# Both ends of a rotary attention stage: early stack loads and ScalarE casts for the first batch, routing of the last batch by halves

### What does this kernel compute?

```python
def attn0(z, W_qkv):                       # 16 heads of 8, plain softmax, n = 1024
    qkv = einsum('bnd,ed->bne', z, W_qkv).reshape(b, n, 16, 3, 8).transpose(3, 0, 2, 1, 4)
    A = softmax(einsum('bhnd,bhmd->bhnm', q, kk) / sqrt(8), axis=-1)
    return einsum('bhnm,bhmd->bhnd', A, v).transpose(0, 2, 1, 3).reshape(b, n, D)

def ffn0(x, w_gate, w_up, w_down):         # fp4_linear rounds rows and weights to FP4 in blocks of 16
    h = silu(fp4_linear(x, w_gate)) * fp4_linear(x, w_up)
    return fp4_linear(h, w_down)

def attn1(x, w_qkv, w_out, b_out):         # rotary, causal; the denominator has neither
    q, k, v = split(x @ w_qkv.T, 3, axis=-1)          # 16 heads of 8
    q_rot, k_rot = rotate(q), rotate(k)
    num = exp(einsum('bhqd,bhkd->bhqk', q_rot, k_rot) / sqrt(8))
    den = sum(exp(einsum('bhqd,bhkd->bhqk', q, k) / sqrt(8)), axis=-1, keepdims=True)
    y = einsum('bhqk,bhkd->bhqd', where(causal, num / den, 0), v)
    return y.transpose(0, 2, 1, 3).reshape(b, c, d) @ w_out.T + b_out

def ffn1(x, router_w, w1, w2, bias):       # 8 experts, top 2, capacity 512 per expert and choice
    scores = softmax(xf @ router_w)
    weights, experts = top_k(scores, 2)
    out = sum over k of dispatch(xf, experts[:, k], w1, w2, 512) * weights[:, k]   # gelu(x w1) w2
    return out + bias

x = L0_attn_z                               # (4, 1024, 128) f32
x = x + attn0(layernorm(x), W_qkv)
x = x + ffn0(layernorm(x), w_gate, w_up, w_down)
x = x + attn1(layernorm(x), w_qkv, w_out, b_out)
x = x + ffn1(layernorm(x), router_w, w1, w2, bias)
```

### Which lines change?

For batch 0: the up-products no longer wait in the schedule for all gates; the layer norm ahead of the projections is done for each half of 512 tokens; ScalarE makes the first part of plain units and the second part of all eight units; and each of the four stack sources of group 0 is loaded as soon as its own two units are stored. For all groups the denominators are taken in the order of token tiles instead of heads, so that those of the first 512 tokens are complete after half of the steps, and a merge waits for its own half. The output bias is added to x earlier, by a task of its own. For the last batch, merge, projection, norm, router, choice and slots are done by halves of 512 tokens; the first half is scheduled into the steps of the last group as far as it fits, and the rest follows the last step.

```diff
 
-        for dst, src in self.copies(st, g):
+        for n in range(len(self.sources)):
+            self.load_one(sp, st, g, n)
+
+    def load_one(self, sp, st, g, n):
+
+        for dst, src in self.copies(st, g)[n * PARTS:(n + 1) * PARTS]:
             sp.dma_start(dst, src).then_inc(self.s_ld[st], 16)
 
...
         upto = (i + 1) * NDEN // len(NUMS)
-        seq += [("den", x // TB, x % TB) for x in range(d, upto)]
+        seq += [("den", x % HG, x // HG) for x in range(d, upto)]
         d = upto
...
     tasks.append((("silu", n), "other", 6.0, [("g", n, t) for t in range(TB)], 0.0))
     for t in range(TB):
-        tasks.append((("u", n, t), "slot", 0.5, [("silu", n)], 0.0))
+        tasks.append((("u", n, t), "slot", 0.5, [("silu", n)] if n else [("g", n, t)], 0.0))
         if t % 2:
             tasks.append((("round_h", n, t // 2), "vector", 7.0, [("u", n, t), ("u", n, t - 1)], 0.0))
...
         tasks.append((("stats", n, c), "vector", 1.2, [("d", n, c)], 0.0))
-    tasks.append((("norm", n, "p"), "vector", 3.8, [("stats", n, 0), ("stats", n, 1)], 0.0))
+    if n:
+        tasks.append((("norm", n, "p"), "vector", 3.8, [("stats", n, 0), ("stats", n, 1)], 0.0))
     for c in range(2):
-        tasks.append((("apply", n, "p", c), "vector", 1.4, [("norm", n, "p")], 0.0))
+        if n == 0:
+
+            tasks.append((("norm", n, "p", c), "vector", 3.3, [("stats", n, c)], 0.0))
+        tasks.append((("apply", n, "p", c), "vector", 1.4, [("norm", n, "p") if n else ("norm", n, "p", c)], 0.0))
         tasks.append((("px", n, c), "slot", 0.7, [("apply", n, "p", c)], 0.0))
-    earlier = []
+    earlier = [("d", n, 1)]
     for c in range(2):
         for k in range(2):
-            tasks.append((("a", n, c, k), "slot", 2.5, [("px", n, c)] + earlier, 0.0))
-            tasks.append((("s", n, c, k), "slot", 3.0, [("a", n, c, k)], 0.0))
+            tasks.append((("a", n, c, k), "slot", 2.5 if n else 1.5, [("px", n, c)] + earlier, 0.0))
+            tasks.append((("s", n, c, k), "slot", 3.0 if n else 2.6, [("a", n, c, k)], 0.0))
             earlier = [("s", n, c, k)]
         tasks.append((("v", n, c), "slot", 0.7, [("px", n, c)], 0.0))
...
 
 
-def merge_tasks(g, first):
-
-    return [(("m", g, half), "slot", 0.9, [("m", g, half - 1), ("fy", g // HG - 1, half)], first) for half in range(2)]
+def merge_tasks(g, first, halves=(0, 1)):
+
+    return [(("m", g, half), "slot", 0.9, [("m", g, half - 1), ("fy", g // HG - 1, half)], first) for half in halves]
+
+
+def bias_task(n):
+
+    return [(("bias", n), "vector", 1.3, [("apply", n, "p", 0), ("apply", n, "p", 1)], 0.0)]
 
 
 def choice_tasks(b, first):
...
     for c in range(2):
         tasks.append((("fy", b, c), "slot", 0.7, [("m", b * HG + HG - 1, c), ("fo", b, c - 1)], first))
-        tasks.append((("fo", b, c), "slot", 0.7, [("fy", b, c)], first))
-        tasks.append((("stats_out", b, c), "vector", 1.8, [("fo", b, c)], first))
-    tasks.append((("norm", b, "r"), "vector", 3.8, [("stats_out", b, 0), ("stats_out", b, 1), ("ps", b - 1)], first))
-    for c in range(2):
-        tasks.append((("apply", b, "r", c), "vector", 1.4, [("norm", b, "r")], first))
-    for c in range(2):
-        tasks.append((("rt", b, c), "slot", 0.7, [("apply", b, "r", c), ("l", b, c - 1)], first))
-        tasks.append((("l", b, c), "slot", 0.2, [("rt", b, c)], first))
-    tasks.append((("top", b), "vector", 0.5, [("l", b, 0), ("l", b, 1)], first))
-    tasks.append((("choice_exp", b), "other", 2.5, [("top", b)], first))
-    tasks.append((("choose", b), "vector", 8.0, [("choice_exp", b)], first))
-    tasks.append((("ps", b), "slot", 3.0, [("choose", b)], first))
-    earlier = [("ps", b)]
-    for k, i in [(k, i) for k in range(2 if b < B - 1 else 1) for i in range(TB)]:
-        tasks.append((("send", b, k, i), "other", 3.0 if b < B - 1 else 0.2, earlier, first))
-        earlier = [("send", b, k, i)]
+        tasks.append((("fo", b, c), "slot", 0.7, [("fy", b, c), ("bias", b)], first))
+        tasks.append((("stats_out", b, c), "vector", 1.2, [("fo", b, c)], first))
+
+    share = 1.0 if b < B - 1 else 0.6
+    earlier = ("ps", b - 1)
+    for cs in [(0, 1)] if b < B - 1 else [(0,), (1,)]:
+        of = (b,) if b < B - 1 else (b,) + cs
+        norm = ("norm", b, "r") + of[1:]
+        tasks.append((norm, "vector", 3.8 * share, [("stats_out", b, c) for c in cs] + [earlier], first))
+        for c in cs:
+            tasks.append((("apply", b, "r", c), "vector", 1.4, [norm], first))
+        for c in cs:
+            tasks.append((("rt", b, c), "slot", 0.7, [("apply", b, "r", c), ("l", b, c - 1)], first))
+            tasks.append((("l", b, c), "slot", 0.2, [("rt", b, c)], first))
+        tasks.append((("top",) + of, "vector", 0.5, [("l", b, c) for c in cs], first))
+        tasks.append((("choice_exp",) + of, "other", 2.5, [("top",) + of], first))
+        tasks.append((("choose",) + of, "vector", 8.0 * share, [("choice_exp",) + of], first))
+        earlier = ("ps",) + of
+        tasks.append((earlier, "slot", 3.0, [("choose",) + of], first))
+        last = earlier
+        for k, i in [(k, i) for k in range(2 if b < B - 1 else 1) for c in cs for i in range(c * TC, (c + 1) * TC)]:
+            tasks.append((("send", b, k, i), "other", 3.0 if b < B - 1 else 0.2, [last], first))
+            last = ("send", b, k, i)
     return tasks
 
...
             tasks += choice
             patient |= {t[0] for t in choice if t[0][0] not in ("fy", "fo")}
-    plans = [paced(middle_tasks(0, U), 7, []), paced(tasks, 1, kept, patient)]
-    plans.append(paced(merge_tasks(G - 1, 0.0) + choice_tasks(B - 1, 0.0), 7, []))
+    first_half = (G - 1) * U + 2.0 + max(place["den", HG - 1, TC - 1], *[u for u, cq in after.items() if cq == 0])
+    last = merge_tasks(G - 1, first_half, (0,)) + choice_tasks(B - 1, first_half)
+    early = [t for t in last if (t[0][3] < TC if t[0][0] == "send" else t[0][-1] == 0)]
+    body = paced(tasks + early, 1, kept, patient)
+    plans = [paced(middle_tasks(0, U), 7, []), [x for x in body if x[0] < G * U - 4.0]]
+    given = {x for _, x in plans[1]}
+    rest = [t for t in tasks + last + merge_tasks(G - 1, 0.0, (1,)) if t[0] not in given]
+    plans.append(paced([t[:4] + (0.0,) for t in rest], 7, []))
 
...
                 elif kind == "m":
-                    pe.wait_ge(s_ev, 2 * (n + 1))
+                    pe.wait_ge(s_ev, 2 * n + label[2] + 1)
                     for i in range(TC):
...
+            def part0(label):
+
+                u = unit_at[label]
+                act.wait_ge(s_f, use[label] + 1)
+                if u >= STORES:
+                    act.wait_ge(s_st[u % STORES], 16 * (u // STORES))
+                act.activation(part[u % STORES][:, 0, :], bank(label), ACT.Copy).then_inc(s_p0, 1)
+
             def work(label):
                 kind, n = label[:2]
                 if kind == "silu" and n:
                     wait_kept(act, ("g", n, TB - 1))
                     act.activation(gate[:, :, :], gate[:, :, :], ACT.Silu).then_inc(s_si, 1)
+                elif kind in ("a", "s") and n == 0:
+                    u = unit_at[label]
+                    if u == 0:
+                        part0(units[0])
+                    if kind == "a":
+                        act.wait_ge(s_kd, kept_at[label][1])
+                    else:
+
+                        if u + 1 < 8:
+                            part0(units[u + 1])
+                        act.wait_ge(s_rest, u // 2 + 1)
+                    act.activation(part[u % STORES][:, 1, :], rest[:, u % 2, :], ACT.Copy).then_inc(s_p1, 1)
                 elif kind == "choice_exp":
-                    act.wait_ge(s_sub, n + 1)
-                    act.activation(e[:, :, :], e[:, :, :], ACT.Exp).then_inc(s_ex, 1)
+                    act.wait_ge(s_sub, choice_at[label[1:]])
...
                 at = part[u % STORES]
-                if u >= STORES:
-                    dve.wait_ge(s_st[u % STORES], 16 * (u // STORES))
                 if u >= 2:
                     dve.wait_ge(s_p2, u - 1)
-                ch.link(dve.tensor_copy(at[:, 0, :], src))
+                if u >= 8 or release is None:
+                    if u >= STORES:
+                        dve.wait_ge(s_st[u % STORES], 16 * (u // STORES))
+                    ch.link(dve.tensor_copy(at[:, 0, :], src))
                 ins = dve.tensor_tensor(rest[:, u % 2, :], src, at[:, 0, :], ALU.subtract)
-                if release is None:
+                if release is not None:
+                    ins.then_inc(s_kd, 1)
+                elif u < 8:
+                    ins.then_inc(s_rest, 1)
+                    dve.wait_ge(s_rest, u // 2 + 1)
+                else:
                     ch.link(ins)
-                else:
-                    ins.then_inc(s_kd, 1)
-                    dve.wait_ge(s_kd, release)
-                dve.tensor_copy(at[:, 1, :], rest[:, u % 2, :]).then_inc(s_p1, 1)
+                if u >= 8:
```

(151 more changed lines are left out.)

### Where does the old version spend its time?

One profiled execution on the slowest core, in us unless ns is written; L12 is line 12 of the kernel. 1 busy time (PEld: TensorE's weight loads), 2 busy tenths in 40 slices (PEclk: granted clock), 3 DMA queues, 4 the chain that ended last, 5 costly groups with the idle time before them and its releaser, 6 DMA issues. The chain is left out here.

```text
span 1989.1 us, 33167 instructions
## 1 busy us (share of the span) xinstructions
PE 1643.0 (83%) x12860; PEld 637.0 (32%) x12944; DVE 1183.4 (59%) x2068; ACT 1451.6 (73%) x2503; POOL 230.6 (12%) x255
## 2 busy tenths in 40 slices
PE   5499999999999999741789888898788888872994
PEld 3122222222222222230334332433233333221673
DVE  8899999999999995376263544445345433103212
ACT  4167887787877788510989999999999999980221
POOL 4400000000000000101000100010001023302454
PEclk9589999999999999875999999999999999995997
DMA  4301110000000100323111221113111212211233
GB/s 139 114 2 31 39 32 26 26 26 26 25 26 30 35 16 1 113 87 124 35 48 48 70 90 48 49 49 111 42 43 53 91 62 70 91 54 34 75 99 110
DMA packets 72077, 113.85 MB, mean 57 GB/s; under 512 B 9282, under 2 KB 58376, under 8 KB 66288
## 3 DMA queue, kind: packets, MB, share of 16 engines
q1 hardware_dynamic: 66672, 94.97, 15.3%
q0 software_dynamic: 5248, 16.75, 2.3%
HBM read 73.58 MB, written 37.95 MB: 56 GB/s over the span
## 5 line engine op out<-in xcount | busy, mean ns | idle before, releaser
L729 ACT ACTIVATE probs<-psS 128x512 f32<-128x512 f32 x1024 | 556.4, 596 | 187.6 <-PE psS L633 186.2
L748 DVE TENSOR_REDUCE max_of_halves<-psM 128x2 f32<-128x1024 f32 x512 | 617.6, 1222 | 46.4 <-PE psM L602 16.8
L1384 ACT ACTIVATE exps<-cpsS 128x1024 bf16<-128x1024 f32 x512 | 535.5, 1079 | 18.4 <-PE cpsS L1176 16.6
L1176 PE MATMUL cpsS<-rotary_stack 128*128 128x512 bf16 x967 | 287.6, 387 | 84.6 <-ACT exps L1384 75.5
L1394 ACT ACTIVATE cprobs<-cpsS 128x1024 f32<-128x1024 f32 x256 | 275.5, 1076 | 67.6 <-PE cpsS L1163 60.5
L653 PE MATMUL psO<-probs,plain_v 128*9 128x256 f32 x4096 | 316.9, 381 | 4.9 <-issue 2.3
L602 PE MATMUL psM<-plain_top 64*128 64x512 bf16 x1024 | 212.1, 395 | 31.9 <-DVE max_of_halves L748 22.7
L633 PE MATMUL psS<-plain_top 64*128 64x512 bf16 x1024 | 213.2, 387 | 7.4 <-issue 6.1
L1159 PE MATMUL cpsS<-rotary_stack 128*128 128x512 bf16 (+3 forms) x741 | 190.7, 332 | 33.8 <-ACT cprobs L1394 32.7
L633 PE MATMUL psS<-plain_rest 64*128 64x512 bf16 x1024 | 207.6, 377 | 0.0
L1176 PEld LDWEIGHTS cpsS<-rotary_stack 128*128 128x128 bf16 x1024 | 74.2, 99 | 269.0 <-ACT exps L1384 219.7
(11 more groups left out here) (266 smaller groups left out, 1626.5 us busy)
## 6 DMA issues: line engine op xcount, KB each, us to landing
rotary_stack<-q_parts SPq DMA_DIRECT2D x48, 192.0 KB
rotary_stack<-k_parts SPq DMA_DIRECT2D x48, 192.0 KB
rotary_stack<-q_rot_parts SPq DMA_DIRECT2D x48, 192.0 KB
rotary_stack<-k_rot_parts SPq DMA_DIRECT2D x48, 192.0 KB
plain_top<-q_parts SPq DMA_DIRECT2D x64, 96.0 KB
plain_top<-k_parts SPq DMA_DIRECT2D x64, 96.0 KB
tokens_taken<-sent_rows POOLq DMA_DIRECT2D x4, 1048.0 KB, 8.0
e_x<-tokens_taken SPq DMA_DIRECT2D x16, 262.0 KB, 3.8
```

The lines of the kernel that those rows point to most:

```text
L729: act.activation(pr[n % SLOTS_P][:, h, :], psS[u % RING][:, :], ACT.Exp, scale=SCALE).then_inc(s_e, 1)
L748: dve.tensor_reduce(mh[g % 2][:, :, hh, t, kh:kh + 1].rearrange("p e o -> p (e o)"), psM[n % 2][:, :, :], AX.X, ALU.max).then_inc(s_r, 1)
L1176: ins = pe.matmul(to[:, kh, :], q[:, x, y_ * P:(y_ + 1) * P], k[:, x, kh * CH:(kh + 1) * CH], start=True, stop=True)
L1384: act.activation(ex[y_ % EX][:, :, :], psS[n % 3][:, :, :], ACT.Exp, scale=SCALE, accum_out=den[:, at:at + 1]).then_inc(s_e, 1)
```

### How long did it take before?

| what | value |
|---|---|
| median of 3 runs | 1983.03 us |
| the profiled execution's own time | 1990.85 us |
| its span | 1989.1 us |
| PE busy | 1643.0 us (83%) |
| ACT busy | 1451.6 us (73%) |
| DVE busy | 1183.4 us (59%) |
| POOL busy | 230.6 us (12%) |

### What did the forecast say?

Two stretches of exposed latency carry the change; between them exps keep ScalarE busy. About 18 us from the front and 13 us from the tail, less 1 us for waits in the body, gave 1953 us, range 1943 to 1966.

### What happened to the run time?

Faster: a run takes 1.6% less time than it did.

The kernel after took 1952.38 us in the median of six runs (1949.19 to 1957.87), the kernel before 1984.82 us in the median of six (1982.87 to 1989.01). The ratio is 0.9836, 95% interval 0.9817 to 0.9854: 32 us less. The forecast was 1953 us.

What follows compares the result with a forecast made beforehand.

Steps and rivals of the forecast that it cites:

- 18: Lead ahead of the first rotary group: up-product reads, half norm, casts and early loads together save about 18 us.
- 13: Tail after the last reciprocal: halving the last batch and moving four sends ahead save about 13 us.
- a loss of 1: Body between lead and tail: 1 us taken off the gain for waits, nothing large added there.
- the casts: Eight units of the lead: casts given to ScalarE save some 6 us, of which waits for part buffers may take 2.
- the overlap of loads with stores: Lead: loading three of four stack sources behind their own stores overlaps about 7 us of the 20.3.
- Reading the up-products without waiting for all gates: Start of the lead: saves about 3 us of VectorE's 4.67 us idle before the first up-product is read.
- the half norm: Lead: norming the first half while TensorE makes the second down-product brings the first unit forward about 4 us.
- The 20.3 us of loads: End of the lead: stack loads after the last store move about 137 GB/s for 20.3 us.
- Half of it: Tail, 32.4 us from last reciprocal to slots: half alone, the first half mostly under the last exps, needs about 21 us.
- leftovers of the first half: Tail: interleaved leftovers of the first half give back about 3 us of the saving.
- Four sends ahead of the rest: Tail, after the slots: four sends at 1.28 us move ahead, saving 5 us.
- The other side: Last group waits for the first half's VectorE chain, and stack loads delay stores: over 31 us, 1990 us; slower 0.03.

### Why was the prediction right, and its parts were not?

**The main cause.** The change took 32 us (1984.8 to 1952.4) out of three places, told apart by runs that left out one or two of them. The exposed lead ahead of the rotary groups (FP4 layer, projections, stores and stack loads of batch 0) became shorter, worth 10 to 12 us. The exposed routing of the last batch became shorter, worth 12 to 14 us. The merge by halves (a merge ends a group and feeds the output projection), with the new order of the denominators and the early bias, was worth 8 us: a kernel with these three alone took 1976.5 us, 0.996 of before, interval 0.9946 to 0.9974. The forecast had 18, 13 and a loss of 1. It met 1953 us by luck: an error of 6 to 8 us in the lead and one of about 9 us in the merges cancelled.

**The lead was overrated: the terms mis-sized are the casts (4 us, none came) and the overlap of loads with stores (7 us, 4 to 5 came).**

- Reading the up-products without waiting for all gates was to save 3 us of a 4.67 us idle, and the half norm 4 us. Counted from the first apply of the lead, the up-products are read after 17.5 us before, 16.4 us in the profiled execution of the kernel after and 14.8 us in three other runs with the changed lead, and the first unit begins after 64.0, 59.2 and 58.0 to 58.7 us. So 5 to 6 of the 7 us came; the two parts were not run one by one.
- Casts on ScalarE were to save 4 us. VectorE's busy time in the units did fall, from 26.2 us with the casts put back to 21.7, but with the casts put back the kernel took 1949.8 us, no more than the 1952.4 with them on ScalarE. New waits took a part: ScalarE waited 3.45 us for a store to free a part buffer, VectorE 1.50 us behind it, and three of VectorE's remaining casts took 1.26 us instead of 0.43 where GpSimd's subtraction ran beside them. What was left, up to 3 us at the last store but only 1 us at the first load, lay ahead of a transfer that set the end: from the first load to the first exp it took 20.6 us with the casts back, 21.5 and 23.4 us without. Why the transfer took longer is not shown.
- Early loads were to overlap 7 us. They are issued 7.5 us earlier against the last store, but putting them back behind all stores cost only 3.7 to 5.4 us (1956.0 us). The stores between them landed after 5.7 and 7.4 us instead of 2.5, and from the first load to the first exp it took 21.5 us instead of 18.8 with the loads alone. The 20.3 us of loads that the forecast started from were also long for this kernel: that trace has 21.3 us from the first load to the first exp, three other runs with the old lead 18.4 to 18.9 us.

A page bears on the long casts. The Trainium skill, "SBUF — State Buffer", section "Who interferes with whom", says that a copy or cast of VectorE in a mode with two ports and a GpSimd instruction exclude each other from a port pair for the whole of an instruction. The trace agrees: the cast begun at 901.05 us ended at 902.31, 0.29 us after GpSimd's subtraction (900.43 to 902.02 us), and the one cast with GpSimd idle, at 896.25 us, took 0.43 us.

**The tail was sized well, in part by luck.** The chain from the last exp to the slots (merge to top-2 choice) took 32.6 us whole. Half of it was to take about 21 us and leftovers of the first half 3 more; it took 21.1 us, leftovers included, because the first half's choice had been made among the last exps, and only its slots, 1.4 us, were left for VectorE's idle time. Four sends ahead of the rest gave the 5 us foretold (from last slots to the first addition of the expert stage 15.2 instead of 20.3 us). With the old lead and the new tail the kernel took 1964.6 us, 11.9 less than with old lead and old tail. The 3 us of leftovers that did not come were offset: 2.5 us of the shorter chain belong to the early bias and a clock that was low in the trace before, and were there without the halves.

**The part in the merges was missed.** The forecast took the middle as unchanged and charged 1 us for new waits; the merges that wait for their own half were put at nothing. In the kernel before, the transposes of a merge had to wait for the second copy of the group's sums. At the first merge VectorE made it late, behind a rounding chain of 6.6 us: TensorE stood 2.76 us there, and ScalarE's exps, which set the pace, 2.80 us. A half that waits for its own copy no longer waits. Putting the two old waits back, with the lead and tail of before, cost 4.5 us by the medians (1976.5 to 1981.0 us) and 5.6 by the ratios. The traces show 2.4 us of it in the group that holds this first merge (50.5 to 52.9 us) and 1.1 us in the fourth, where a stack load comes late; at the other merges the waits cost nothing that shows. The other 2.4 us are about what the tail is shorter without the halves (32.6 to 30.2 us): 1.4 us for two bias additions that fell out of the chain, and 0.9 us for a projection that met a low clock in the trace before. Early bias and denominator order were not run one by one.

**The other side did not come.** Waits of ScalarE and TensorE for the first half's chain in the last group were the way to a slower kernel. The exp of the first half's choice ran with no idle time before it, and the last group took 47.6 to 47.8 us from its first exp to its last in all eight kernels, with the tail old or new. Stores delayed by loads did come, landing 3 to 5 us later, and cost a part of the lead's gain only.

### What carries over to other kernels?

Price a wait that a change loosens for every stage, not only the two that it is made for: here one at a single merge was worth as much as a term of the forecast. Find it by group: 14 of 16 groups showed nothing. Taking 4.5 us of work off an engine that was busy 26.2 of 27.7 us shortened its stretch by 0.8 to 3.0 us and the kernel not at all; follow what comes behind (here part buffers, stores and loads) before pricing the work. Loads moved ahead of stores in one queue delayed those stores here, and what waits for the last store lost a part of the overlap.

### What did the runs show of the hardware?

A VectorE cast of 128x512 from float32 to bfloat16 within SBUF took 0.43 us alone and 1.26 us beside a GpSimd subtraction, which itself took 1.59 us instead of 1.16. It was so at three casts in each of three kernels with the new casts.

The granted clock of TensorE at the first gates and up-products differed between runs of the same instructions. Windows of the kernel after, from 12.5 us after the first apply (columns as above, the clock third from the end):

```profile
843.37:847.37 4.00, 3.57 (x9) 2.58 (x10) 0.44 (x2) 1.34 (x3) 1.24 (x4) 0.50 0.07 29
```

and of the run with the new lead and the old tail:

```profile
841.86:845.86 4.00, 3.58 (x15) 2.52 (x16) 1.89 (x4) 1.80 (x4) 1.14 (x3) 1.00 0.09 39
```

At 0.50, the 1.2 GHz level, TensorE did 9 matmuls in 4 us of which it was busy 3.57, at 1.00, 2.4 GHz, 15 in 3.58; in the first of the two, the first up-product was read 1.6 us later, counted from the first apply. The engine had the same work before it in both: transposes and gate products with idle time between.

With no store beside them, the stack loads held the DMA share at 0.45 and 147 GB/s (run with the loads behind all stores), and at 0.46 and 137 GB/s in the kernel before. The Trainium skill, "DMA: Bandwidth & Descriptors", section "Why a DMA increments its semaphore by 16 and not by 1", says that a copy is spread over the largest number of engines up to 16 that divides the slowest dimension of both sides; with 24 rows on one side and 8 on the other that would be, as an estimate, 8 of 16 engines. The share of 0.45 with loads alone agrees; no run here changed the shape.
